# Moving the second batch's key work ahead of the first maxima

## The edit

For the second batch: its last key chunk (k1_2) and the value chunk v0_2 are computed right after the spread of q, in banks 2 and 3, and the first maxima product waits until both have been read. ScalarE no longer copies the chunks whole with the shift added (`whole`); VectorE makes the rests from the unshifted product in one instruction (`rest`, as batch 0 did), and GpSimd makes the third parts only. All the second parts come before the first exponential. The fetch of the second batch's keys is issued as two halves of the windows, 0 to 3 and 4 to 7. At the start of the kernel the first transposes precede the layer norm's spread, the bias products come three steps later, and two warm-up products are dropped.

```
-K_WINDOWS = ((0, 4), (4, 8)), ((0, 8),)
+K_WINDOWS = ((0, 4), (4, 8)), ((0, 4), (4, 8))
...
-         + ["k0_0", "k0_1", "rT1", "k0_2", "wc1", "k1_0", "k1_1", "k1_2", "v0_2", "m0"]
+         + ["k0_0", "k0_1", "rT1", "k0_2", "wc1", "k1_0", "k1_1", "m0"]
-APART = {"v0_0": 5, "v0_1": 6}
+APART = {"k1_2": 2, "v0_0": 5, "v0_1": 6, "v0_2": 3}
...
 # SyncE
-            whole = K_WINDOWS[1][0]
+            early, late = K_WINDOWS[1]
             store(1, 0)
             store(1, 1)
-            fetch_part(1, whole, 0)
+            fetch_part(1, early, 0)
             store(1, 2)
-            fetch_part(1, whole, 1)
-            fetch_part(1, whole, 2)
+            fetch_part(1, early, 1)
+            fetch_part(1, early, 2)
+            for part in range(3):
+                fetch_part(1, late, part)
...
 # GpSimd
             for c in range(NC):
-                rest(1, c)
-                if c:
-                    third_part(1, c - 1)
-            third_part(1, NC - 1)
+                third_part(1, c)
...
 # TensorE, start
-            biases()
-            idle(2)
+            transposes(0, 0)
             layer_norm_spread(0)
-            transposes(0, 0)
             transposes(1, 0)
...
             transposes(1, 1)
+            biases()
             pe.wait_ge(sem("q0T_ready"), 1)
...
 # TensorE, after the spread of q
+            keys(1, 2)
+            value_projection(0, 2)
...
                 if n == 0:
+                    pe.wait_ge(*been_read("k1_2"))
+                    pe.wait_ge(*been_read("v0_2"))
...
                 maxima(k)
-                if k == 2:
-                    keys(1, 2)
-                if k == 4:
-                    value_projection(0, 2)
...
 # ScalarE
-            for c in range(NC):
-                first_part(1, c)
-                whole(1, c)
-                if c:
-                    second_part(1, c - 1)
+            first_part(1, 0)
+            first_part(1, 1)
+            second_part(1, 0)
+            first_part(1, 2)
+            second_part(1, 1)
             copy_values(0, 2)
+            second_part(1, 2)
             copy_maxima(0)
...
-                if n == 0:
-                    second_part(1, NC - 1)
...
 # VectorE, after its share of qblk
+            scale_keys(1, 1)
+            rest(1, 0)
+            scale_keys(1, 2)
+            rest(1, 1)
+            rest(1, 2)
...
             for n in range(FIRST):
                 pass_maxima(n)
-                if n in (1, 3):
-                    scale_keys(1, 1 + n // 2)
```

More of the change, by code:

```diff
@@ L776, in second_part @@
                 run(kpc[b][:, 1, at], kr[b][:, at], ACT.Copy).then_inc(sem(f"kpart{b}_1"), 1)
-            def whole(b, c):
-                at = slice(c * CH, (c + 1) * CH)
-                run(kr[b][:, at], kr[b][:, at], ACT.Identity, bias=kc[:, b:b + 1]).then_inc(sem(f"k{b}_whole"), 1)
             def copy_values(b, c):
```

## What the kernel has to compute

```
# first layer: x (16,56,128), prototypes = ctx_1024 (16,1500,128), anchor = cond_1024 (16,128)
nx = layer_norm(x) * gamma + beta
evidence = softmax(nx@Wq @ (ctx@Wk)^T / sqrt(128)) @ (ctx@Wv)
combined = concat(nx, evidence, anchor)
x1 = x + sigmoid(gate(combined)) * (routed_experts(combined) @ out_w + out_b)
# second layer: conditioned layer norms, then attention of 16 heads of 8 over 1500 keys
xq, xkv = ada_ln(x1, cond), ada_ln(ctx, cond)
q = xq@Wq + bq;  k, v = split(xkv@Wkv + bkv)
out = x1 + (softmax(q k^T / sqrt(8)) @ v) @ Wp + bp      # per head
```

## The kernel as it stood

| what | value |
|---|---|
| time, median of 3 runs | 119.77 us (118.36 to 121.95) |
| profiled execution: time, and span of its slowest core | 118.4 us, 116.6 us |
| spans of the 8 cores | 112.2 to 116.6 us |
| busy: TensorE, VectorE, ScalarE, GpSimd | 80%, 61%, 49%, 12% |
| ScalarE first part of a chunk (L771), second part (L776) | 710 ns, 616 ns |
| ScalarE whole copy of a chunk (L781) | 700 ns |
| ScalarE copy of one value tile (L789), four to a chunk | 369 ns |
| VectorE scaling of a chunk (L1043), and reduction of one maxima product (L1136) | 670 ns, 672 ns |
| GpSimd subtraction of a chunk (L362, L369) | 1132 ns |
| preparing the first maxima's bf16 parts on VectorE (L1143 to L1147), 55.8 to 57.6 us | 1.8 us |

### Its profile

How to read it: one execution, slowest core, us unless ns; L and a number is a source line. 1 busy time by engine, 2 the same in 40 slices (tenths; PEclk the granted TensorE clock), 3 DMA queues, 4 the chain that set the end, 5 groups by cost and what they waited for, 6 DMA issues and landing times.

```text
span 116.5 us, 2585 instructions; the slowest of 8 cores (112.2 to 116.6 us)
## 1 busy us (share of the span) xinstructions
PE 92.9 (80%) x983; PEld 62.9 (54%) x983; DVE 71.4 (61%) x210; ACT 57.3 (49%) x137; POOL 13.5 (12%) x32
## 2 busy tenths in 40 slices
PE   5988999999996960395799880299987999999932
PEld 2644569978664740143385640174654766766621
DVE  0477888936958982089869791042688987802130
ACT  4326425305556565048649770052355576787710
POOL 7000000064000003009640011000000000000000
PEclk9999999999999999559679999555699999999996
DMA  3899815482054487899749994300000000000000
GB/s 104 148 266 275 291 49 159 150 243 104 20 202 193 141 179 193 187 136 218 249 153 175 230 320 71 113 6 0 0 0 6 0 0 6 0 15 0 8 0 10
DMA packets 5512, 13.46 MB, mean 116 GB/s; under 512 B 1113, under 2 KB 1369, under 8 KB 5500
## 3 DMA queue, kind: packets, MB, share of 16 engines
q1 hardware_dynamic: 5500, 13.30, 42.9%
HBM read 10.73 MB, written 2.37 MB: 112 GB/s over the span
## 4 chain that ended last, share of the span: by engine, by line
PE 40%; DMA 24%; DVE 13%; issue 9%; ACT 6%; SPq 5%; DVEq 0%; ACTq 0%
PE bank L683 9%; PE bank L629 9%; DMA k_scr<-kpc 8%; DMA rB<-r_scr 7%; PE bank L661 6%; DMA ctxn<-ctx 4%; DMA kst<-k_scr 4%; SPq L254 3%; DVE mx L1136 3%; PE bank L424 3%; PE bank L453 2%; PE bank L702 2%; DVE kr L1043 2%; DMA r_scr<-rT 2%; SPq L303 2%
## 5 line engine op out<-in xcount | busy, mean ns | idle before, releaser
L1136 DVE TENSOR_REDUCE mx<-bank 112x1 f32<-112x500 f32 x48 | 30.5, 672 | 19.6 <-PE bank L629 19.6
L629 PE MATMUL bank<-kst,qblk 98*128 98x500 bf16 x48 | 19.9, 451 | 12.1 <-DMA kst<-k_scr 5.5
L876 ACT ACTIVATE pd<-bank 125x448 f32<-125x448 f32 x20 | 10.6, 544 | 16.3 <-PE bank L661 16.2
L661 PE MATMUL bank<-qblk,kst 98*128 98x112 bf16 x192 | 18.1, 224 | 0.4 <-ACT pf L876 0.2
L661 PEld LDWEIGHTS bank<-qblk,kst 98*128 98x128 bf16 x192 | 14.2, 105 | 7.6 <-issue 2.7
L629 PEld LDWEIGHTS bank<-kst,qblk 98*128 98x128 bf16 x48 | 4.8, 108 | 17.9 <-issue 9.0
L876 ACT ACTIVATE P0T<-bank 125x448 f32<-125x448 f32 x15 | 7.9, 543 | 4.2 <-PE bank L661 4.0
L683 PE MATMUL bank<-pd,vs 125*32 125x112 f32 x160 | 9.1, 291 | 0.0
L1154 DVE RECIPROCAL rsum<-bank 128x112 f32<-128x112 f32 x4 | 3.4, 852 | 7.9 <-PE bank L693 7.9
L771 ACT ACTIVATE kpc<-kr,kc 128x500 bf16<-128x500 f32 x6 | 4.3, 710 | 7.0 <-DVE kr L1043 7.0
L461 PE MATMUL bank<-wsc,ctxT 128*125 128x128 f32 x48 | 7.2, 299 | 0.4 <-ACT vs L789 0.4
(11 more groups left out here) (194 smaller groups left out, 156.3 us busy)
## 6 DMA issues: line engine op xcount, KB each, us to landing
k_scr<-kpc SPq DMA_DIRECT2D x6, 375.0 KB, 4.6
kst<-k_scr SPq DMA_DIRECT2D x6, 375.0 KB, 6.8
kst<-k_scr SPq DMA_DIRECT2D x11, 187.5 KB, 4.6
rB<-r_scr SPq DMA_DIRECT2D x2, 750.0 KB, 6.6
ctxn<-ctx SPq DMA_DIRECT2D x6, 224.0 KB
pd<-D SPq DMA_DIRECT2D x1, 513.5 KB, 3.7
pe<-E SPq DMA_DIRECT2D x1, 512.0 KB, 8.5
pd<-D SPq DMA_DIRECT2D x1, 449.5 KB, 6.4
```

Source lines behind the costliest of these rows:

```text
L629: mm(bank[maxima_bank(n)][:, 0:CH], qblk[:, b, w, :], kst[b][:, w, c * CH:(c + 1) * CH], start=True, stop=True).then_inc(sem("a_full"), 1)
L661: last = mm(scB[n % 2][:, j * W2:(j + 1) * W2], kst[b][:, w, t * KP:t * KP + KW], qblk[:, b, w, 0:W2], start=True, stop=True)
L876: run(prob[n % NPROB], scB[n % 2][0:KP, 0:HW * W2], ACT.Exp).then_inc(sem("exp_done"), 1)
L1136: v.tensor_reduce(mx[:, n // NC, n % NC:n % NC + 1], bank[maxima_bank(n)][0:W2, 0:CH], AX.X, ALU.max).then_inc(sem("a_free"), 1)
```

## Measured

Faster: a run takes 5.0% less time than it did.

The changed kernel takes 113.24 us (median of 4 runs, 112.92 to 114.09); the kernel before, with further runs beside it, 120.86 us (118.36 to 122.41). The ratio is 0.9501, 95% interval 0.936 to 0.9642: 5% faster. The profiled execution took 113.1 us with a span of 111.2 us; the cores end at 107.1 to 111.2 us (before 112.2 to 116.6). Every ratio in this document leaves out disturbed executions, which run some per cent longer, so it is not the quotient of the medians, and of the kernel with only its start put back one run of four was undisturbed, so its total carries no verdict.

The account below looks back on a forecast made before the run. The prediction took TensorE's stop for the second batch's late keys as the limit: 4.3 (stop) + 2 (clock after it) + 0.4 (start) = 6.7 us off 119.8, giving 113.1 us, range 110.8 to 116.8.

Parts of the forecast that it names:

- The stop of TensorE at the second batch's first maxima: TensorE's wait for the last fetched key part of the second batch; claimed to go, saving 4.3 us.
- their stores go out from 52 us: Second batch's key stores, claimed to go out from 52 us, straight behind the first batch's fetches.
- The keys land near 67 us, 4 us before TensorE asks: First half of the second batch's key windows, claimed to land near 67 us at 207 GB/s; TensorE asks at 71.
- 2 us more from the clock behind the stop: TensorE's 12 us after the stop, clock 0.74: full clock expected, 3.1 us, of which 2 counted.
- The first maxima come three us later and nothing is lost: First maxima wait for the v0_2 copy until about 52.2 us, 3.1 us later; net cost claimed about zero.
- the forecast of about zero: Net of later first maxima against 3.4 us TensorE and 1.3 us VectorE work leaving the following stretch, and faster maxima preparation.
- The other side, that the clock stays low longer and eats 3 us: Rival: first maxima three us late, nothing regained, low clock over the denser stretch eating 3 us more: 119 us; no own chance.
- 0.4 us from the start: Kernel start: two warm-up matmuls, 0.96 us, leave the chain; gain limited to 0.4 us by arriving context data.

## Afterwards

### Why the prediction was right in its time and wrong in its cause

The forecast was 113.1 us, in a range of 110.8 to 116.8, with 0.82 for faster; the median is 113.24. That the two are so close is partly luck: the part of the change that did the work was credited to another part, and 1.5 us that it did not price were lost again in a start that came about 2 us later. Step by step:

- **The stop of TensorE at the second batch's first maxima, where it waits for the fetched keys, goes, with 4.3 us: right.** It was 4.3 to 6.5 us by core before; after, 0.8 us is the most on any core.
- **It goes because the second batch's key parts are ready earlier and their stores go out from 52 us: wrong.** This is the step that failed. The third part was ready at 55.7 us on the slowest core instead of 61.3, but its store was issued at 63.0 us, where it had been issued at 62.3 before (medians of the eight cores: 61.5 in both), because SyncE's program puts the first fetch in front of it. Before, that fetch stood behind the second part's store, which waited for ScalarE; now it waits for the first part's store to land. The first part's store, issued 1.9 us earlier and right behind the first batch's fetches, spent that lead in the queue: landed at 59.6 us against 58.5.
- **The main cause is the fetch in halves.** With the keys fetched in two halves of the windows and nothing else changed, on the kernel before, the kernel took 113.04 us against 119.29, ratio 0.948 (0.940 to 0.956). With everything else of the change and the fetch whole it took 119.86 us, ratio 1.013 (1.002 to 1.024). Halved, 0.56 MB instead of 1.1 MB stands in front of the third part's store, and the last fetch that TensorE waits for is half as big. The store lands at 67.7 us instead of 70.7 and the keys at 70.9 instead of 75.3 (medians of the eight cores); the work ahead alone brings the keys to 73.5. The prediction used the halves for the size of one transfer and never priced them as a change of their own.
- **The keys land near 67 us, 4 us before TensorE asks: too early by 2.6 us.** They land at 69.6 us in the whole change, median of the cores, and TensorE starts on them at 70.9 us. Four cores have 2.1 to 2.5 us to spare and the other four 0.13 us or less, so there the keys are still at the limit. With the halved fetch alone three cores still wait for them 2.1 to 2.6 us, a fourth 0.8 and a fifth 0.5 us.
- **2 us more from the clock behind the stop: right.** With 18 matmuls of no use put in the stop and nothing else changed the clock behind it went to 1.00, from 0.68 to 0.94 by core, and the time to 117.52 us, ratio 0.982 (0.976 to 0.989), 2.1 us.
- **The first maxima come three us later and nothing is lost: nearly right; 1.6 us were gained.** They wait 3.8 us for the copy of v0_2. From the spread of q to the first exponential the median core took 14.9 us before and 13.3 us after. With ScalarE's whole copies and GpSimd's rests put back, and the work left in its new place, it took 14.75 us: for the place alone the forecast of about zero was right, and taking the copies away, which the forecast did not price, brought about 1.5 us. What pays for the later start of the maxima is in part, as foreseen, in VectorE's rows. Preparing the first maxima ran beside GpSimd's subtractions before, and no longer does. VectorE, 50 to 60 us, before (L1147, L1145) and after (L1138, L1136), each with its mean ns after the comma:

```profile
L1147 DVE TENSOR_TENSOR nm_parts<-nm,nm_parts 112x2 bf16<-112x2 f32 x1 | 1.0, 1045 | 0.0
L1145 DVE CAST nm_parts<-nm 112x2 bf16<-112x2 f32 x1 | 0.5, 504 | 0.0
```

```profile
L1136 DVE CAST nm_parts<-nm 112x2 bf16<-112x2 f32 x1 | 0.2, 170 | 0.0
L1138 DVE TENSOR_TENSOR nm_parts<-nm,nm_parts 112x2 bf16<-112x2 f32 x1 | 0.2, 163 | 0.0
```

- **The other side, that the clock stays low longer and eats 3 us: it did not.** From 44 to 74 us the granted clock was 0.83 on core 2 before and 0.83 on core 4 after, the slowest cores of the two.
- **0.4 us from the start: wrong in sign.** x1, the result of the first layer, was ready at 34.9 to 37.6 us before and at 35.5 to 39.9 us after, 39.5 and 39.9 on the two cores that end last. With only the two warm-up matmuls put back into the changed kernel it was 34.8 to 36.0 on all eight.

Why, then, does the whole change not beat the halved fetch alone, if it saves 1.6 us ahead of the first exponential? Two things were seen. The late start takes it back: the spread of q begins at 44.7 us in the median, against 42.6 with the halved fetch alone. And where the start is put right, the keys are the limit again: with the two warm-up matmuls back TensorE waits 0.9 to 3.0 us for them on every core and the kernel takes 115.26 us, ratio 0.959 (0.941 to 0.977), no faster. There the keys land at 71.3 us, though the first exponential runs at 56.1 us instead of 58.0 (medians). So the pace of stores and fetches sets when the second batch can begin, and the change moved mostly the work ahead of them. That reordering SyncE's program, with the third part's store ahead of the first fetch, would free the early work is an argument from the traces; it was not tried. Nor is it shown why the work ahead with the fetch whole is no faster, by its ratio a per cent slower, than the kernel before, though its keys land 1.8 us earlier; x1 at 37.7 to 38.7 us on four of its cores is the likely part.

### What to carry to other kernels

When a consumer waits for a transfer, follow the chain through the issuing engine's program before crediting an earlier producer: data that is ready 6 us earlier gains little if its store stands behind a wait for something else, or behind a full queue. Then split what is in the queue by when it is needed; here fetching the half that is needed first brought a stop of 4.3 to 6.5 us down to 2.6 us or less, where the earlier work alone left up to 5.8 us of it. And judge a change of several parts by running its parts alone: a right total says little about which part earned it.

### What the runs showed of the hardware

- A stop of TensorE costs more than its length. After 4.3 to 6.5 us without work the granted clock was 0.68 to 0.94, by core, from 76 to 88 us, and filling the stop with useless products gave 2.1 us back although the keys landed no earlier.
- Two warm-up matmuls of 0.3 us each, in front of the first transposes, went with a faster TensorE in the 10 us that follow. Without them core 4 waited 1.07 us for data at 6.4 us and its matmuls took up to twice as long until about 17 us, 1.94 us against 1.06 for four first scores. In six profiled executions x1 was later than 37.5 us on 6 of 16 cores without the two products in the new order, on 1 of 24 with the old start and on none of 8 with the new order and the two products. That is one execution of each kernel, and warm-ups do not always help: in the kernel before, which has the two, core 2 still took 1.88 us for eight transposes at 9.5 us, as core 4 did without the two. The granted clock that the profile lists for that stretch is 1.00 in all of these, so here it is the matmuls' own durations that show it.
- VectorE's smallest instructions can take several times as long beside GpSimd: a copy of 112 x 2 elements took 504 ns and a subtraction 1045 ns while GpSimd subtracted a chunk, and 170 and 163 ns without it. On core 2 before, the subtraction began 0.1 us after one of GpSimd's, of 1132 ns, and ended with it, at 57.6 us. The Trainium skill, "SBUF — State Buffer", section "SBUF: two separate sides", describes one port pair that the two engines share and hold for a whole instruction; the trace agrees.
